# Adjacency rows packed in order of weight, with one index search over the whole row per eight slots

### Which function is being tuned?

```python
_w = (1.0 + jnp.arange(2048)) ** (-0.5); _w = _w / _w.mean()
_pij = jnp.clip(0.0078125 * _w[:, None] * _w[None, :], 0.0, 1.0)
adj = (uniform < _pij or eye) * uniform(0.05, 1)
...
x = ln(x + relu(adj @ (x @ W0) + b0))
x = ln(x + (d * (adj + I) * d) @ (x @ W1))           # d = rsqrt(row sums)
x = ln(x + x @ W_self + (adj @ x / deg) @ W_neigh)
# layer 3, per pair (i, j):
s = x @ msg_w[:, :D].T;  d = x @ msg_w[:, D:].T
messages = gelu(s[:, None, :] + d[None, :, :] + msg_b)
agg = einsum('ijd,ij->id', messages, adj)
x = ln(x + (ln(gelu([x, agg] @ upd_w.T + upd_b) + x) * ln_w + ln_b))
```

### Which lines change?

Each row is cut into 8, 16 or 12 contiguous column ranges of growing width in place of 8 or 16 interleaved ones, and the top eight of each are taken. Then, eight at a time, the largest weights are drawn from these candidates straight into `wslot`, and their columns are found by one `max_index` over the whole row into `jslot`. The ordering by column key, and the multiply-and-sum per slot that fetched its weight, are gone. `pack_in` comes free at the last index search. Packing groups become (0-3), (4-7), (8-11); the last four stay.

```diff
-SEGS = [8] + [16] * 4 + [8] * 11
+SEGS = [8] + [16] * 4 + [12] * 11
-PACKS = [(0, 3), (3, 6), (6, 10), (10, T - LATE)]
+PACKS = [(0, 4), (4, 8), (8, T - LATE)]
...
-            for t in range(*PACKS[3]):
-                count_nonzeros(t)
...
-                for g in range(nseg):
-                    ins = nc.vector.max(cand[:, 8 * g:8 * g + 8], src[:, g::nseg])
+                edges = [w * k * k // SEGS[t] ** 2 for k in range(SEGS[t] + 1)]
+                for g in range(SEGS[t]):
+                    ins = nc.vector.max(cand[:, 8 * g:8 * g + 8], src[:, edges[g]:edges[g + 1]])
                 link(ins)
-                for g in range(nseg):
-                    ins = nc.vector.max_index(cpos[:, 8 * g:8 * g + 8], cand[:, 8 * g:8 * g + 8], src[:, g::nseg])
+                rounds = (K + 7) // 8
+                for q in range(rounds):
+                    top = wslot[:, S0 + 8 * q:S0 + 8 * q + 8]
+                    link(nc.vector.max(top, c if q == 0 else work))
+                    if q < rounds - 1:
+                        link(nc.vector.match_replace(work, top, c if q == 0 else work, 0.0))
+                    ins = nc.vector.max_index((jslot if t else cpos)[:, (S0 if t else 0) + 8 * q:(S0 if t else 0) + 8 * q + 8], top, src)
                 ins.then_inc(s_pfree, 1)
...
-                link(... out=work, in0=p, scalar=float(nseg), in1=seg_f[:, 0:C] ...)
-                link(... out=key, in0=c, scalar=0.0, in1=work, op0=ALU.is_gt, op1=ALU.mult)
-                for q in range(rounds):
-                    link(nc.vector.max(keys[:, 8 * q:8 * q + 8], key if q == 0 else work))
-                    if q < rounds - 1:
-                        link(nc.vector.match_replace(work, keys[:, 8 * q:8 * q + 8], key if q == 0 else work, 0.0))
...
-                for k in range(K):
-                    if k >= 2:
-                        dve.wait_ge(s_dchain, chain[0] - 1)
-                    step(nc.vector.scalar_tensor_tensor(out=cjunk[:, k % 2, 0:C], in0=key, scalar=keys[:, k:k + 1], in1=c,
-                                                   op0=ALU.is_equal, op1=ALU.mult,
-                                                   accum_out=wslot[:, SLOT0[t] + k:SLOT0[t] + k + 1]))
...
-            for t in range(*PACKS[3]):
-                pack(t)
```

More of the change, by code:

```diff
@@ L53 @@
 SLOTS = [16, 42, 38, 31, 29, 25, 24, 20, 23, 19, 20, 21, 19, 21, 20, 17]
-SEGS = [8] + [16] * 4 + [8] * 11
+SEGS = [8] + [16] * 4 + [12] * 11
 MAXC = 8 * max(SEGS)
-MAXK = 48
+TINY = 1e-37
 SLOT0 = [sum(SLOTS[:t]) for t in range(T + 1)]
@@ L132, in build @@
         cpos = sb("cpos", [P, MAXC], U32)
-        seg_f = sb("seg_f", [P, MAXC])
-        ckey = sb("ckey", [P, MAXC])
         cwork = sb("cwork", [P, MAXC])
         cjunk = sb("cjunk", [P, 2, MAXC])
[L137 to L140, removed]
+        wslot = sb("wslot", [P, SLOT0[T] + 8])
+        jslot = sb("jslot", [P, SLOT0[T] + 8], U32)
         pool = adjT_sb[:, :, :].rearrange("p t n -> p (t n)")
@@ L187, in build @@
         s_const = sem("constants_ready")
-        NCONST = 8
+        NCONST = 7
         s_dis = sem("dis_ready")
@@ L279, in read_flag @@
             eng.wait_ge(s_flag, 1)
-            return eng.value_load(flag_i[0:1, 0:1], min_val=0, max_val=P * T * (MAXK + 2))
+            return eng.value_load(flag_i[0:1, 0:1], min_val=0, max_val=P * T * (max(SLOTS) + 2))
         @block.sync
@@ L288, in _ @@
                 sp.dma_start(adjT_sb[:, J, :], adjT[J * P:(J + 1) * P, :]).then_inc(s_adjT[J], 16)
-            for t in range(EARLY, PACKS[3][0] + 2):
+            for t in range(EARLY, T - LATE):
                 load_pack_in(sp, t)
@@ L325, in _ @@
                 pl.memset(m[:, :], v).then_inc(s_pchain, 1)
-            pl.iota(seg_i, pattern=[[1, max(SEGS)], [0, 8]], base=1, channel_multiplier=0).then_inc(s_pchain, 1)
             for m, v in ((ones_row, 1.0), (ones_col, 1.0), (eps_ln, LN_EPS), (eps_deg, DEG_EPS)):
@@ L331, in _ @@
             ins.then_inc(s_const, 1)
-            pl.wait_ge(s_pchain, 3)
+            pl.wait_ge(s_pchain, 2)
             pl.affine_select(out=ident[:, :], in_=ident[:, :], compare_op=ALU.not_equal, fill=1.0,
                              base=0, pattern=[[-1, P]], channel_multiplier=1).then_inc(s_const, 1)
-            pl.tensor_copy(seg_f[:, :], seg_i).then_inc(s_const, 1)
-            n = 3
+            n = 2
             for d in range(-P // G + 1, P // G):
@@ L618, in pack @@
             def pack(t):
[L620 to L623, removed]
+                K, S0 = SLOTS[t], SLOT0[t]
+                w = N if t else N // QV
+                edges = [w * k * k // SEGS[t] ** 2 for k in range(SEGS[t] + 1)]
+                c, work = cand[:, 0:8 * SEGS[t]], cwork[:, 0:8 * SEGS[t]]
+                src = pack_in[:, t % 2, 0:w]
@@ L630, in pack @@
+                for q in range(rounds):
[4 more added lines that the diff above has]
+                    ins = nc.vector.max_index((jslot if t else cpos)[:, (S0 if t else 0) + 8 * q:(S0 if t else 0) + 8 * q + 8], top, src)
                 ins.then_inc(s_pfree, 1)
                 dve.wait_ge(s_pfree, t + 1)
-                link(nc.vector.scalar_tensor_tensor(out=work, in0=p, scalar=float(nseg), in1=seg_f[:, 0:C],
-                                                    op0=ALU.mult, op1=ALU.add))
@@ L635, in pack @@
-                step(nc.vector.tensor_scalar(cjunk[:, 1, 0:C], c, 0.0, 0.0, ALU.is_gt, ALU.add, accum_out=found[:, t:t + 1]))
-                link(nc.vector.scalar_tensor_tensor(out=key, in0=c, scalar=0.0, in1=work, op0=ALU.is_gt, op1=ALU.mult))
-                rounds = (K + 7) // 8
-                for q in range(rounds):
-                    link(nc.vector.max(keys[:, 8 * q:8 * q + 8], key if q == 0 else work))
-                    if q < rounds - 1:
-                        link(nc.vector.match_replace(work, keys[:, 8 * q:8 * q + 8], key if q == 0 else work, 0.0))
@@ L643, in pack @@
-                link(nc.vector.scalar_tensor_tensor(out=cjunk[:, 0, 0:K - 1], in0=keys[:, 0:K - 1], scalar=0.5,
-                                                    in1=keys[:, 1:K], op0=ALU.max, op1=ALU.is_equal,
-                                                    accum_out=twice[:, t:t + 1]))
-                for k in range(K):
-                    if k >= 2:
-                        dve.wait_ge(s_dchain, chain[0] - 1)
-                    step(nc.vector.scalar_tensor_tensor(out=cjunk[:, k % 2, 0:C], in0=key, scalar=keys[:, k:k + 1], in1=c,
-                                                   op0=ALU.is_equal, op1=ALU.mult,
-                                                   accum_out=wslot[:, SLOT0[t] + k:SLOT0[t] + k + 1]))
@@ L653, in pack @@
[L653 to L658, removed]
+                nc.vector.tensor_scalar(cjunk[:, 1, 0:8 * SEGS[t]], c, 0.0, 0.0, ALU.is_gt, ALU.add, accum_out=found[:, t:t + 1])
@@ new lines, in pack @@
+                ins = nc.vector.scalar_tensor_tensor(out=cjunk[:, 0, 0:K - 1], in0=wslot[:, S0:S0 + K - 1], scalar=TINY,
+                                                     in1=wslot[:, S0 + 1:S0 + K], op0=ALU.max, op1=ALU.is_equal,
+                                                     accum_out=twice[:, t:t + 1])
+                if t == 0:
+                    link(ins)
+                    ins = nc.vector.tensor_scalar(jslot[:, 0:K], cpos[:, 0:K], float(QV), quarter[:, :], ALU.mult, ALU.add)
```

### What did one profiled run look like?

How to read it: one execution, slowest core, us unless ns; L and a number is a source line. 1 busy time by engine, 2 the same in 40 slices (tenths; PEclk the granted TensorE clock), 3 DMA queues, 4 the chain that set the end, 5 groups by cost and what they waited for, 6 DMA issues and landing times.

```text
span 836.2 us, 8639 instructions
## 1 busy us (share of the span) xinstructions
PE 639.1 (76%) x2387; PEld 371.0 (44%) x2416; DVE 688.6 (82%) x2329; ACT 388.9 (47%) x448; POOL 474.1 (57%) x475
## 2 busy tenths in 40 slices
PE   3994459994999389799765766755799959869883
PEld 1441245443544365455333434433456536446542
DVE  4999987999999999688647898999988676787763
ACT  3010103610364033787544574746677646666622
POOL 4995001420142007777777777757677777777760
PEclk9997556997799696899998786978899979979987
DMA  9960100321032111415163727324235343445530
GB/s 341 420 281 25 51 0 1 101 76 50 1 114 87 51 55 54 154 50 52 49 42 73 88 53 102 51 43 51 44 54 51 51 60 55 53 66 52 46 64 18
DMA packets 24379, 65.48 MB, mean 78 GB/s; under 512 B 7541, under 2 KB 12794, under 8 KB 20362
## 3 DMA queue, kind: packets, MB, share of 16 engines
q0 software_dynamic: 13472, 28.40, 24.5%
q1 hardware_dynamic: 8832, 31.53, 10.0%
q10 hardware_dynamic: 2026, 4.98, 1.7%
HBM read 62.72 MB, written 2.10 MB: 78 GB/s over the span
## 4 chain that ended last, share of the span: by engine, by line
DVE 45%; PE 30%; POOL 12%; issue 6%; DMA 4%; ACT 3%; PEldq 0%; DVEq 0%; POOLq 0%; SPq 0%; ACTq 0%
PE ps L808 19%; DVE cjunk L649 13%; POOL adjT_sb L402 12%; PE psB L808 11%; DVE cpos L629 8%; DVE cand L626 7%; DMA adjT_sb<-msg_dst_rows,jslot 3%; DVE bn L575 2%; DVE keys L639 2%; DVE adjT_sb L735 2%; DVE cwork L641 1%; DVE X L587 1%; DMA X<-in_x 1%; DVE cwork L633 1%; DVE ckey L636 1%
## 5 line engine op out<-in xcount | busy, mean ns | idle before, releaser
L402 POOL DMA_INDIRECT adjT_sb<-msg_dst_rows,jslot x385 | 377.3, 980 | 175.1 <-issue 113.4
L735 DVE SCALAR_TENSOR_TENSOR adjT_sb<-adjT_sb,psB 128x1024 f32<-128x1024 f32 x192 | 226.8, 1218 | 91.0 <-PE psB L808 79.8
L521 ACT ACTIVATE adjT_sb<-adjT_sb 128x1024 f32<-128x1024 f32 x192 | 217.8, 1146 | 113.4 <-DVE adjT_sb L735 113.4
L808 PE MATMUL ps<-adjT_sb,ident 128*128 128x512 f32 (+3 forms) x408 | 192.0, 589 | 20.6 <-DMA adjT_sb<-msg_dst_rows,jslot 20.5
L808 PE MATMUL ps<-adjT_sb 128*128 128x128 f32 (+1 forms) x770 | 111.5, 290 | 74.5 <-DVE adjT_sb L744 53.5
L808 PEld LDWEIGHTS ps<-adjT_sb 128*128 128x128 f32 x770 | 108.1, 204 | 123.9 <-issue 63.9
L808 PE MATMUL ps<-adjT_sb,X 128*128 128x512 f32 x256 | 115.1, 611 | 14.4 <-DMA adjT_sb<-in_adjT 14.4
L649 DVE SCALAR_TENSOR_TENSOR cjunk<-ckey,keys,cand 128x64 f32<-128x64 f32 (+1 forms) x385 | 117.8, 372 | 0.6
L808 PEld LDWEIGHTS ps<-adjT_sb,ident 128*128 128x128 f32 x408 | 78.7, 199 | 88.1 <-issue 41.7
L808 PE MATMUL psB<-parts,sel_bf 128*128 128x512 bf16 x355 | 102.6, 404 | 9.6 <-ACT adjT_sb L540 3.8
L373 POOL TENSOR_TENSOR xs<-xs,parts 128x1024 f32<-128x1024 f32 x6 | 12.8, 2126 | 136.4 <-ACT parts L456 136.4
(11 more groups left out here) (116 smaller groups left out, 537.9 us busy)
## 6 DMA issues: line engine op xcount, KB each, us to landing
adjT_sb<-in_adjT SPq DMA_DIRECT2D x16, 1024.0 KB, 7.7
pack_in<-in_adj SPq DMA_DIRECT2D x11, 1024.0 KB, 5.0
adjT_sb<-msg_dst_rows,jslot POOLq DMA_INDIRECT x385, 2.9
pack_in<-in_adj ACTq DMA_DIRECT2D x4, 1024.0 KB, 5.1
xs<-in_adj POOLq DMA_DIRECT2D x24, 128.0 KB, 2.9
msg_dst_rows<-adjT_sb SPq DMA_DIRECT2D x4, 256.0 KB, 2.3
out<-adjT_sb SPq DMA_DIRECT2D x4, 256.0 KB, 3.5
pack_in<-in_adjV ACTq DMA_DIRECT2D x1, 256.0 KB, 2.8
```

The costliest lines, as they stand in the source:

```text
L402: pl.indirect_dma_start(edge[:, g % RING, k, :], None, table, bass.IndirectOffsetOnAxis(ap=jslot[:, FIRST[g] + k:FIRST[g] + k + 1], axis=0 ...
L521: act.activation(gel[:, h, :], dT[:, h * HW:(h + 1) * HW], ACT.Gelu, bias=sT[:, bass.ds(col, 1)] if not isinstance(col, int) else sT[:, co ...
L735: nc.vector.scalar_tensor_tensor(out=junk[:, h, :], in0=gel[:, h, :], scalar=1.0, in1=psB[h][:, :], op0=ALU.mult, op1=ALU.mult, accum_out= ...
L808: return nc.tensor.matmul(out_, l, r, start=start, stop=stop)
```

### What were the times without the change?

| | us |
|---|---|
| TensorE busy | 639.1 |
| VectorE busy | 688.6 |
| ScalarE busy | 388.9 |
| GpSimd busy | 474.1 (gathers 377.3) |
| VectorE packing of tile 0, first reduction to last index | 10.7 to 45.2 |
| VectorE packing of tile 1 | 45.2 to 84.6 |
| VectorE packing of tile 2, then three additions | 84.65 to 109.6, to 116.6 |
| packing of tiles 3 to 5 | 141.6 to 206.9 |
| packing of tiles 6 to 9 | 222.2 to 286.7 |
| packing of tiles 12 to 15 begins at | 448.5, 491.9, 535.5, 574.1 |
| TensorE's product of layer 0 ends | 72.2 |

### What was expected?

VectorE's packing was taken to bound the first three layers and GpSimd's gathers the message stage; gains of 22, 7, 12 and 9 us sum to 50 us, giving 788 us, 8 times in 10 between 771 and 806.

### Did it help?

Faster: a run takes 7.4% less time than it did.

The changed kernel takes 776.57 us, the median of 4 runs (774.53 to 778.62), against 837.5 us before on the same chip: a ratio of 0.9256, 95% interval 0.9221 to 0.9291, or 61 us less. The profiled execution took 778.62 us, with a span of 776.8.

A forecast was written before the change was run, and what follows sets the result against it.

The forecast's parts named there:

- 2 ns a column for interleaved reads: VectorE's searches: interleaved 256-column searches take about 0.6 us, near 2 ns a column; contiguous maxima about 1 ns.
- 2350 were forecast: VectorE's index search over a whole row of 2048 contiguous columns: 2.35 us at about 1 ns a column.
- The strongest way to a slower kernel: Searches of tiles 1 to 11: 2 ns at any stride, 86 us dearer, about 875 us; chance slower 0.09.
- 22 us forecast: Layer 0: tiles 0 to 3 and the additions end near 94 us instead of 116.6, so 22 us less.
- The packing terms: Layer 0: VectorE packs tiles 0 to 3 in about 10 + 25 + 21 + 17 us.
- the forecast's own prices: VectorE's packing: range maxima 3 us, a round 3.1 us; 13 us for three rounds, 16 four, 20 five, 24 six.
- no obstacle: Layer 0: TensorE's product, at 72 us, does not limit the gain of 22 us.
- 7 and 12 forecast: Layer 1: 58 us for four tiles instead of 65.3 for three, 7 less; layer 2: 52 instead of 64.5, 12 less.
- 9 forecast: Message stage: four late packs shrink 3 us each; GpSimd wins back 9 us of its 10.9 us wait.

### Why the forecast of a gain was right, and 11 us short

**Main cause.** VectorE's packing of the adjacency was the work that ended last ahead of layer 3, and the instruction per slot (385 small multiply-and-sums) was the largest part of it. With these sums alone put back into the changed kernel it took 884.9 us instead of 776.6: 108 us. The net gain is smaller, 61 us. One reason is that the new design searches longer (53 whole-row searches at 2.29 us, 121 us busy, against 160 short ones, 76 us), while its range maxima are shorter (46 us against 67); another is that more of the sums that were put back fell beside GpSimd's additions and onto the path. How much each takes was not measured.

**Part of that cause is a collision.** In layer 0 GpSimd adds up the adjacency, 12 additions of 4.5 us. Sums of VectorE that started while one ran ended with it: 4.52 us instead of 0.28, several times over, so that the 16 sums of tile 0 took 24.6 us. With 11 additions cut to 32 columns and all loads kept, the kernel before fell from 839.2 to 803.5 us, the changed one only by about 4, to 772.2 us. So with the collision nearly away on both sides the change is worth 31 us, and about half of the measured 61 us is the collision that it no longer meets. The old kernel with short additions ran once, but its trace says the same: its row sums start 33.5 us earlier than with whole additions, in the changed kernel 2.1 us earlier, where TensorE is the one that comes last. The Trainium skill, "SBUF — State Buffer", section "Who interferes with whom", states the rule: a VectorE instruction with two SBUF inputs contends with a GpSimd instruction that reads SBUF, one with a single input outside the two-port modes does not. The trace agrees: maxima and index searches, with one input, kept their pace beside the additions (16 maxima in 4.56 us in tile 1, 4.46 in tile 2 after the additions were over).

**Contiguous against interleaved columns.** The forecast took 2 ns a column for interleaved reads, from the search of 256 columns, and 1 ns for contiguous ones, from maxima of 64 and 128 columns, and applied the second to the index search over the whole row. It was right: 2285 ns for 2048 columns, where 2350 were forecast. The strongest way to a slower kernel, 2 ns at any stride, is excluded by the run of the kernel before with contiguous ranges, where 256 columns went from 617 to 418 ns and the kernel from 839.2 to 811.5 us. In the changed kernel, interleaving the maxima again cost 11 us (787.4). The Trainium skill, "SBUF — State Buffer", section "Door 1: The DMA port swizzle (why `[64,N]` ≈ `[32,N]`)", puts the free stride of f32 at four elements, by lines of 16 bytes; the strides here are 8, 12 and 16, and the traces agree that they are not free. No run here tried a stride of four or less.

**Layer 0: 22 us forecast, 35.0 measured. This is the step that was mis-sized.** Three errors had one sign. The packing terms (10 + 25 + 21 + 17 us from 10.7 on) and 7 us of additions make 91 us and not the 94 that was written. Tile 0 was given 10 us without a sum; it was through in 4.1 us, at 14.9, before GpSimd began to add at 17 us. Tiles 2 and 3 took 19.0 and 15.3 us instead of 21 and 17: by the forecast's own prices (3 us of maxima and 3.1 a round, five rounds and four) they come to 18.5 and 15.4, and the rest was added without a reason. Tile 1 took 25.4 us, as forecast. The forecast also called TensorE's product, which ends at 72 us, no obstacle. It nearly was one: behind the product TensorE has projections to do and came free for the row sums at 79.5 us, 2.1 us before they could start. The old kernel had hidden this, as TensorE there waited 23.64 us for a copy by ScalarE, which stood behind VectorE's searches, and 9.16 us more for VectorE itself.

**Layers 1 and 2: 7 and 12 forecast, 10.1 and 12.5 measured.** The four tiles of layer 1 took 55.1 us, not 58, as a tile of three rounds took 11.9 us, not 13. In layer 1 TensorE's wait of 10.79 us was used up nearly whole; in both layers VectorE and TensorE now end together, and TensorE's wait at these places is down to 0.55 and 0.36 us.

**Message stage: 9 forecast, 8.5 measured, then 6.7 lost elsewhere.** In both kernels GpSimd issues a gather every 1.25 us, 0.94 busy and 0.30 idle, where it waits for no buffer. The four late packs mattered only where the ring of buffers stood full, 10.9 us before and 2.1 after. What was not forecast is 4.1 us lost between layer 2 and the first gather, where TensorE's granted clock was 0.68 instead of 0.91, and 2.6 us behind the last gather, where it was 0.69 instead of 0.77.

Together the forecast's 22 + 7 + 12 + 9 = 50 us became 35.0 + 10.1 + 12.5 + 8.5 - 6.7 = 59.4 us between the two profiled executions, and 61 between the medians. So the mechanism was right. That the total missed by no more than 11 us is in part luck: layers 0 to 2 won some 16 us beyond the forecast, and the two stretches at a lower clock, which it did not have, took back 6.7 us.

**The regrouping of tiles** brought nothing that can be measured: with the old groups the changed kernel took 774.1 us. Three tiles in layer 0 only make VectorE wait for GpSimd, and two tiles before the message stage fit where it had idled for 32 us.

### What carries over to other kernels?

Count the small instructions per item beside the wide ones per tile. Here one whole-row search of 2.29 us per eight slots replaced both the short searches and eight sums of 0.21 to 0.27 us each at their bare pace, and far more where they were held. Where two engines work side by side, look at the longest of a group of small instructions, not at its mean. One that lasts as long as the neighbour's instruction may be held by it, and cutting the neighbour's instruction short tells. And read the other engine's idle time at every join of a stage, also where it comes through a third engine. In layers 1 and 2 the one wait of 11 and 13 us was about what could be won; in layer 0 the wait before the row sums, 9.16 us, was not the cap, as 23.64 us more stood behind ScalarE.

### What did the runs show of the hardware that was not expected?

- TensorE's clock took back part of a gain, and the pause before the stretch does not settle it alone. From the third projection of layer 2 to the first gather the kernel before took 23.1 us at a granted clock of 0.91, after a wait of 12.84 us, and the changed kernel 27.1 us at 0.68, after 0.36 us. With the maxima interleaved it was 23.2 us at 0.87 after 4.02 us of waiting, but in the old kernel with contiguous ranges 27.1 us at 0.63 after 3.33 us, and with the sums put back into the changed kernel 25.9 us at 0.63 after 22.15 us. What decides between them no run here shows.
- The accumulating form of the one-input comparison (`TENSOR_SCALAR_CACHE_REDUCE`) took 0.28 us beside a whole addition of GpSimd, while the two-input comparison behind it took 4.28 us. In the kernel before a plain one-input `TENSOR_SCALAR` was held as well, 4.44 us for 16 columns, against 0.23 us with the additions cut short. The Trainium skill, "SBUF — State Buffer", section "Who interferes with whom", says that `tensor_scalar` can enter a two-port mode, in which it contends with GpSimd, but not in the form that also writes out its accumulator; the traces agree with both.
- The gathers moved the same 28.40 MB in both kernels, but took 24.5% of the DMA engines' time before and 14.9% after. The share goes with the design: 25.2 and 26.9% in the two other runs of the old kernel, 12.3 to 14.2% in the four other runs of the changed one. Two things differ between the designs. By the code every unfilled slot of the old kernel fetches row 0, while the changed one takes for it the column of a zero, which need not be the same; and the slots stand in order of column before, of weight after. Neither was tried alone. The pace of the gathers did not change with the share (492.2 us from first to last in the old kernel with contiguous ranges, 492.1 in the changed one).
